# Graph attention, second layer: three gathered queues with running sums replaced by one merged queue summed by matmuls

### What does this kernel compute?

```python
h = jnp.maximum(_layernorm(x, axis=-1), 0.0)
x = x + neighbour_max(h, adj)          # max of h over the neighbours, 0 without neighbours
h = jnp.maximum(_layernorm(x, axis=-1), 0.0)
# graph attention layer:
h = h @ W
e = leaky_relu((h @ a_src)[:, None] + (h @ a_dst)[None, :], 0.2)
valid = (adj > 0) & (h.sum(axis=1) != 0)[None, :]
att = softmax(where(valid, e, -1e9), axis=1);  att = where(valid, att, 0.0)
L = valid.sum(axis=1);  top = att.max(axis=1)
attention = where(att >= 1e-4, att, 0.0) * L[:, None]
attention = where((top > 1e-4)[:, None], attention, 0.0)
x = x + elu(h + attention @ h)
```

### What was edited?

Layer 1 keeps its three queues, but its pads now read 128 zero rows (N + p for lane p) instead of one. During the accumulation of layer 1, VectorE also merges the three queues of a lane, without tile 0, into one sorted queue of 136 places (`merge_round`, `merged`) and turns the indices by 32x32 transposes, so that in layer 2 the places stand on the partitions. Layer 2 is then cut into 32 units (a unit: one lane of each of the four 32-lane quarters), gathered in four batches of 12, 12, 4 and 4 units, 4 gathers for each unit and one more for each 4 units, 136 in all. For each batch VectorE evaluates the softmax over all 136 places (`weights`), builds for each unit five 128x128 matrices that hold a place's weight in the column of its node (`spots`), and TensorE sums the rows by 160 matmuls in PSUM. The ends of layer 2 and their stores are gone; ELU and the output follow batch by batch in the turned order. The host turns every second tile of the node order round ("folded"), so the lanes' sums of neighbours differ less, and turns the output back.

```diff
-CAP1 = (44, 84, 48)
-ORDER = ((0, 1, 2), (1, 2, 0))
+ORDER = (0, 1, 2)
+KG, KE = 4, 8
+K1 = 32 * KG + KE
+QUAD = 32 // KE
+BATCH = (12, 12, 4, 4)
+KEEP = 102
+SBUFS = 4
...
-    t0 = nc.dram_tensor("h0_rows", [N + 1, F], f32, kind="Internal").ap()
-    t1 = nc.dram_tensor("h_rows", [N + 1, ROW], f32, kind="Internal").ap()
+    t0 = nc.dram_tensor("h0_rows", [N + P, F], f32, kind="Internal").ap()
+    t1 = nc.dram_tensor("h_rows", [N + P, ROW], f32, kind="Internal").ap()
+    x1d = nc.dram_tensor("x1_rows", [N, F], f32, kind="Internal").ap()
+    own0 = nc.dram_tensor("dense_rows", [P, F], f32, kind="Internal").ap()
...
+        PER = [n * KG + n // QUAD for n in BATCH]
+        BASE = [sum(PER[:k]) % KEEP for k in range(len(BATCH))]
...
+            sp.wait_ge(x1_ready, 1)
+            sp.dma_start(x1d.rearrange("(t p) f -> p t f", p=P), xs[:, :, :]).then_inc(x1_in, 16)
+            sp.wait_ge(own_ready, 1)
+            sp.dma_start(own0, y0).then_inc(own_in, 16)
+            for b in range(4):
+                sp.dma_start(hT[32 * b:32 * b + 32, :, :], h_turned[b, :, :, 0:F]).then_inc(hT_in, 16)
+            sp.wait_ge(x1_in, 16)
+            for b in range(4):
+                sp.dma_start(xT[32 * b:32 * b + 32, :, :], x1_turned[b]).then_inc(xT_in, 16)
+            sp.wait_ge(own_in, 16)
+            sp.wait_ge(hT_in, 16 * 4)
+            for b in range(4):
+                sp.dma_start(hT[32 * b:32 * b + 1, :, :], own_turned[b:b + 1]).then_inc(hT_in, 16)
+            for k in range(len(BATCH)):
+                us = slice(FIRST_UNIT[k], FIRST_UNIT[k + 1])
+                sp.wait_ge(elu["o"], FIRST_UNIT[k + 1] // 4)
+                for b in range(4):
+                    sp.dma_start(out_turned[b, :, us, :], oT[32 * b:32 * b + 32, us, :]).then_inc(elu["in"], 16)
+            sp.wait_ge(elu["in"], 16 * 4 * len(BATCH))
...
+            def gather_row(row, at, k):
+                gp.indirect_dma_start(rowsG[:, row, :], None, t1, bass.IndirectOffsetOnAxis(ap=at, axis=0),
+                                      bounds_check=None).then_inc(gath1[k], 16)
+            gp.wait_ge(t1_in, 16 * 8)
+            gp.wait_ge(l1_queue, 1)
+            gp.wait_ge(chunk_used, L0CH)
+            for k in range(len(BATCH)):
+                first, last = FIRST_UNIT[k], FIRST_UNIT[k + 1]
+                for u in range(first, last):
+                    for j in range(KG):
+                        row = row_of(u, j)
+                        before = [w for w in range(first) if row in [row_of(w, i) for i in range(KG + 1)]]
+                        if before:
+                            gp.wait_ge(unit_done, before[-1] + 1)
+                        gather_row(row, idxS[:, j, u:u + 1], k)
+                for q in range(first // QUAD, last // QUAD):
+                    row = row_of(q * QUAD, KG)
+                    before = [w for w in range(first) if row in [row_of(w, i) for i in range(KG + 1)]]
+                    if before:
+                        gp.wait_ge(unit_done, before[-1] + 1)
+                    gather_row(row, idxE[:, q:q + 1], k)
...
-            def weigh(g):
-                nth = ORDER[1].index(g)
-                act.wait_ge(exq, nth + 1)
-                c1 = CAP1[g]
-                nc.scalar.activation(qv[:, 4, 0:c1], qv[:, 4, 0:c1], ACT.Exp)
-                nc.scalar.activation(qv[:, 5, 0:c1], qv[:, 5, 0:c1], ACT.Exp).then_inc(exq_done, 1)
-                act.wait_ge(w_ready, nth + 1)
-                for e in range(c1):
-                    k = K1ST[g] + e
-                    if k >= 4:
-                        act.wait_ge(wg_used, k - 3)
-                    n = FIRST[1, g] + e // CH
-                    nc.scalar.activation(WG[:, k % 4, :], G[:, slot(n) * CH + e % CH, 0:F], ACT.Copy,
-                                         scale=wq[g][:, e:e + 1]).then_inc(wg_ready, 1)
+            def softmax_exps(k):
+                act.wait_ge(exq, k + 1)
+                nc.scalar.activation(qv[:, 4, :], qv[:, 4, :], ACT.Exp)
+                nc.scalar.activation(qv[:, 5, :], qv[:, 5, :], ACT.Exp).then_inc(exq_done, 1)
+            def elu_exps(q):
+                us = slice(4 * q, 4 * q + 4)
+                act.wait_ge(elu["z"], q + 1)
+                nc.scalar.activation(oT[:, us, :], hT[:, us, :], ACT.Relu, scale=-1.0).then_inc(elu["neg"], 1)
+                act.wait_ge(elu["neg"], q + 1)
+                nc.scalar.activation(oT[:, us, :], oT[:, us, :], ACT.Exp, scale=-1.0).then_inc(elu["ez"], 1)
...
+            for u in range(32):
+                for j in range(KG + 1):
+                    n = u * (KG + 1) + j
+                    pe.wait_ge(s_ready, n + 1)
+                    last = nc.tensor.matmul(units(u), SM[:, n % SBUFS, :], rowsG[:, row_of(u, j), 0:F],
+                                            start=j == 0, stop=j == KG)
+                    last.then_inc(s_used, 1)
+                pe.wait_ge(s_used, (u + 1) * (KG + 1))
+                pe.sem_inc(unit_done, 1)
...
-                inc(v.tensor_scalar(pad[:, 0:cap], q_, float(M8), float(2 * N), ALU.is_lt, ALU.mult))
+                kept = cat[:, sum(CAP[:g]):sum(CAP[:g + 1])]
+                done(v.tensor_scalar(qe[:, 0:cap], q_, float(M8 if g else TILE), None, ALU.is_ge))
+                done(v.scalar_tensor_tensor(kept, q_, float(T0G[g] * TILE), qe[:, 0:cap], ALU.add, ALU.mult))
+                inc(v.tensor_scalar(pad[:, 0:cap], q_, float(M8), padrow[:, 0:1], ALU.is_lt, ALU.mult))
                 done(v.tensor_copy(qi[:, 0:cap], q_))
                 inc(v.tensor_scalar(qn[:, 0:cap], qi[:, 0:cap], 2, N // 2 - 8, ALU.logical_shift_right, ALU.bitwise_and))
                 inc(v.tensor_scalar(qb[:, 0:cap], qi[:, 0:cap], 16, 7, ALU.bitwise_and, ALU.logical_shift_left))
                 done(v.tensor_scalar(idx[g][:, :], qi[:, 0:cap], 7, None, ALU.bitwise_and))
                 done(v.tensor_tensor(qn[:, 0:cap], qn[:, 0:cap], qb[:, 0:cap], ALU.bitwise_or))
                 done(v.tensor_tensor(idx[g][:, :], idx[g][:, :], qn[:, 0:cap], ALU.bitwise_or))
-                done(v.tensor_tensor(idx[g][:, :], idx[g][:, :], pad[:, 0:cap], ALU.add))
-                done(v.tensor_scalar(idx[g][:, :], idx[g][:, :], N, None, ALU.min))
...
+            def merge_round(step):
+                r, what = divmod(step, 2)
+                top = M[:, r * M8:(r + 1) * M8]
+                if what == 0:
+                    done(v.max(top, cat))
+                elif r + 1 < K1 // M8:
+                    done(v.match_replace(cat, top, cat, 0.0))
+            def flat(x):
+                return x[:, :, :].rearrange("p c u -> p (c u)")
+            def turned(out_, extra, x):
+                four = turn[:, 0, 0:32]
+                inc(v.transpose(out_, x[:, 0:32 * KG]))
+                done(v.tensor_copy(four.rearrange("p (r k) -> p r k", k=KE),
+                                   x[:, None, 32 * KG:K1].to_broadcast([P, QUAD, KE])))
+                done(v.transpose(extra, four))
...
+            MERGE = 2 * (K1 // M8)
             for n in range(BEHIND, L0CH):
+                for step in range(3 * (n - BEHIND), min(3 * (n - BEHIND) + 3, MERGE)):
+                    merge_round(step)
+                if n == BEHIND + -(-MERGE // 3):
+                    merged()
                 accumulate(n)
...
+            done(v.tensor_tensor(y0, HR[:, 0, 0:F], A[:, 0, :], ALU.add))
+            v.sem_inc(own_ready, 1)
+            done(v.memset(sqm, 0.0))
+            for t in range(1, NT):
+                done(v.tensor_scalar(qem, tfm, float(t), S[:, t:t + 1], ALU.is_equal, ALU.mult))
+                done(v.tensor_tensor(sqm, sqm, qem, ALU.add))
...
+            def weights(k):
+                D, VV, u, m, ex, exn, z, top = (qv[:, j, :] for j in range(8))
+                first, nb = FIRST_UNIT[k], BATCH[k]
+                v.wait_ge(gath1[k], 16 * PER[k])
+                for what, lane_ in ((0, D), (1, VV)):
+                    plain = turn[:, what, 0:32 * KG].rearrange("p (c u) -> p c u", u=32)[:, :, first:first + nb]
+                    extra = turn[:, what, 32 * KG:].rearrange("p (q r) -> p q r", r=QUAD)[:, first // QUAD:(first + nb) // QUAD, :]
+                    inc(v.tensor_copy(plain, rowsG[:, BASE[k]:BASE[k] + KG * nb, F + what].rearrange("p (c u) -> p c u", u=nb)))
+                    inc(v.tensor_copy(extra, rowsG[:, BASE[k] + KG * nb:BASE[k] + PER[k], F + what:F + what + 1]
+                                      .to_broadcast([P, nb // QUAD, QUAD])))
                 v.wait_ge(dve, own[0])
-                inc(v.scalar_tensor_tensor(VV, tf[g][:, 0:c1], float(T0G[g] == 0), VV, ALU.is_ge, ALU.mult))
-                done(v.tensor_tensor(u, D, sq[g], ALU.add))
-                inc(v.tensor_scalar(D, nq[g][:, :], -1.0, float(N), ALU.mult, ALU.add))
+                for what, lane_ in ((0, D), (1, VV)):
+                    inc(v.transpose(lane_[:, 0:32 * KG], turn[:, what, 0:32 * KG]))
```

(202 more changed lines are left out.)

111 lines of the change are left out of this document (63 added, 48 removed).

### What does the profiler show before the change?

The page is one execution under the profiler, slowest core; times in us unless marked ns, Lnnn a source line. Parts: engine busy times, 40 slices in busy tenths (PEclk is TensorE's granted clock), DMA queues, the critical chain, the costliest instruction groups (busy, mean ns, idle before and its releaser), DMA issues.

```text
span 722.9 us, 6451 instructions
## 1 busy us (share of the span) xinstructions
PE 179.6 (25%) x1430; PEld 149.2 (21%) x1430; DVE 494.0 (68%) x1698; ACT 250.5 (35%) x403; POOL 480.0 (66%) x479
## 2 busy tenths in 40 slices
PE   0415569753352343000000467006000000000000
PEld 0314356542241343000000457006000000000000
DVE  8898988988996569838622872973840488076488
ACT  2568947443243352000000351122000098036085
POOL 7300177778777777637777716887777777777773
PEclk9957585655555566555555679657655555555555
DMA  8979969999999999985567235111239558946255
GB/s 322 362 254 375 378 240 385 363 261 218 220 225 278 364 381 185 64 153 195 199 72 112 71 104 172 26 37 45 53 53 42 68 168 155 103 121 199 53 195 164
DMA packets 40729, 134.40 MB, mean 186 GB/s; under 512 B 9147, under 2 KB 21568, under 8 KB 36464
## 3 DMA queue, kind: packets, MB, share of 16 engines
q1 hardware_dynamic: 20442, 96.31, 34.8%
q0 software_dynamic: 14688, 30.29, 31.2%
q10 hardware_dynamic: 5564, 7.44, 2.8%
HBM read 101.73 MB, written 32.28 MB: 185 GB/s over the span
## 4 chain that ended last, share of the span: by engine, by line
DVE 30%; POOL 27%; DMA 20%; issue 14%; ACT 6%; PE 2%; ACTq 1%; DVEq 1%; SPq 0%; POOLq 0%; PEldq 0%
POOL gathered L379 26%; DMA arena<-in_adj_t 12%; DVE running L774 6%; DVE K L818 4%; DMA gathered<-h_rows,idx 4%; DMA running<-running 3%; DVE diag L728 2%; DVE Q L927 1%; ACT running L450 1%; PE ps L578 1%; ACT arena L426 1%; ACT arena L466 1%; DVE L_rest L929 1%; DVE st L1085 1%; DVE qv L847 1%
## 5 line engine op out<-in xcount | busy, mean ns | idle before, releaser
L379 POOL DMA_INDIRECT gathered<-h_rows,idx x396 | 394.0, 995 | 191.6 <-issue 118.8
L578 PE MATMUL ps<-diag,arena 128*128 128x128 f16 x1024 | 108.4, 293 | 137.2 <-ACT arena L426 61.8
L578 PEld LDWEIGHTS ps<-diag,arena 128*128 128x128 f16 x1024 | 95.3, 137 | 155.0 <-DVE K L818 78.0
L818 DVE MAX8 K<-ps 128x8 f32<-128x256 f32 x248 | 100.6, 420 | 30.7 <-PE ps L578 29.5
L426 ACT ACTIVATE arena<-arena 128x4096 f16<-128x4096 int32 x22 | 79.5, 3612 | 93.8 <-DMA arena<-in_adj_t 74.7
L774 DVE SCALAR_TENSOR_TENSOR running<-running,cont,gathered 128x128 f32<-128x128 f32 x217 | 75.0, 345 | 46.4 <-DMA gathered<-h_rows,idx 30.1
L393 POOL DMA_INDIRECT arena<-running,eidx x63 | 61.4, 975 | 31.0 <-issue 18.9
L540 ACT ACTIVATE arena<-gathered,arena 128x128 f32<-128x128 f32 x176 | 66.5, 400 | 19.4 <-DVEq L1209 15.8
L774 DVE SCALAR_TENSOR_TENSOR running<-running,cont,arena 128x128 f32<-128x128 f32 x173 | 61.1, 353 | 10.3 <-ACT arena L540 4.6
L497 ACT ACTIVATE sd<-mv,epsb 128x4 f32<-128x4 f32 x8 | 2.4, 297 | 137.6 <-DVEq L1090 137.6
L1176 DVE COPY qv<-gathered 128x8 f32<-128x8 f32 (+1 forms) x23 | 3.8, 199 | 67.7 <-DMA gathered<-h_rows,idx 67.4
(11 more groups left out here) (218 smaller groups left out, 442.8 us busy)
## 6 DMA issues: line engine op xcount, KB each, us to landing
arena<-in_adj_t SPq DMA_DIRECT2D x32, 2048.0 KB, 14.9
running<-running SPq DMA_DIRECT2D x38, 512.0 KB, 3.0
gathered<-h_rows,idx POOLq DMA_INDIRECT x396, 6.6
running<-running ACTq DMA_DIRECT2D x10, 512.0 KB, 21.6
h_rows<-arena SPq DMA_DIRECT2D x8, 260.0 KB, 3.2
h_rows<-running ACTq DMA_DIRECT2D x1, 2048.0 KB, 7.7
arena<-in_adj SPq DMA_DIRECT2D x1, 2048.0 KB, 10.1
out<-arena SPq DMA_DIRECT2D x8, 256.0 KB, 2.2
```

The lines of the kernel that those rows point to most:

```text
L379: gp.indirect_dma_start(G[:, slot(n) * CH + e, 0:wide], None, src, bass.IndirectOffsetOnAxis(ap=idx[g][:, c * CH + e:c * CH + e + 1], axis=0),
L578: last = nc.tensor.matmul(ps[0][:, bank, at:at + P], mask[s][:, col:col + P], diag[:, c, :], start=c < 2, stop=c >= 2)
L818: ins = v.max(K[:, t % 2, s * M8:(s + 1) * M8], ps[0][:, s // 2, s % 2 * 2 * P:(s % 2 + 1) * 2 * P])
```

### How fast was the old version?

| what | value |
|---|---|
| time, median of 3 (range) | 732.12 us (729.36 to 733.81) |
| the profiled execution's own time | 724.72 us |
| its span in the profile | 722.9 us |
| VectorE busy | 494.0 us, 68% |
| GpSimd busy | 480.0 us, 66% |
| ScalarE busy | 250.5 us, 35% |
| TensorE matmul busy | 179.6 us, 25% |
| DMA | 134.40 MB, mean 186 GB/s |

### Did it help?

Faster: a run takes 8.7% less time than it did.

The kernel after takes 667.71 us, median of 4 runs (667.03 to 669.01), against 731.96 us before; the ratio is 0.9127, with a 95% interval of 0.9095 to 0.9158. The forecast was 665 us.

A forecast was written before the change was run, and what follows sets the result against it. GpSimd's gather issues (1.25 us each) bound the kernel before, VectorE the tail after: second batch at 571 us, then softmaxes 42, matrices 30, five sums at 2, store 3, span 656 instead of 723; 665 us, range 635 to 698.

The forecast's parts named there:

- What bounds the second layer: Layer 2: GpSimd issues one indirect gather every 1.25 us, whatever it fetches; 207 gathers, about 259 us, become 136, 170 us.
- The start of the second layer: Layer 2 would start near 424 us, not 436.60, as GpSimd's 12.09 us wait for a store goes.
- The merge hidden in gaps: Layer 1: merging adds an estimated 25 us on VectorE, mostly hidden in gaps where it waited for gathers.
- The second batch: Layer 2: gather 102 lands near 571 us: 424 + 102 x 1.25 + 18 for stretched gathers + 2.
- The tail behind the second batch: After 571 us, on VectorE: softmaxes 42 us, 100 weight matrices with matmuls 30, five sums and ELU at 2, store 3.
- The rival: Tail: with four weight buffers each matrix pays a 1.1 us VectorE-TensorE round trip; 80 us more, 745 us; chance of slower 0.04.
- The sum: Whole kernel: the span ends near 656 us instead of 723, 67 us less, so 665 us measured.

### Why was the prediction right?

**The main cause.** The kernel fell from 732 to 667.7 us because GpSimd, which issues one indirect gather every 1.25 us and sets the pace of both layers, has less to issue and stops less. Two parts of the change do this. The merged queue needs 136 gathers in the second layer instead of 207 (176 rows and 31 ends): with the pads put back on one row, the kernel after still took 689.4 us, 5.4% under the kernel before, and its second layer lasted 251.4 us instead of 286.3. Spreading the pads over 128 rows took the kernel before, with nothing else changed, to 711.7 us, 2.4% under it; it removed a 12.1 us stop of GpSimd in the first layer. That these 5.4% come from the fewer issues, and not from another part of the change, is read from the traces: before, GpSimd issued through the second layer with no wait over 0.3 us from 436.60 to 712.65 us, and only 10.2 us came behind. No run changed the number of gathers in the kernel before.

- **What bounds the second layer** was read rightly: GpSimd's issues, not the landing of its gathers. With the pads spread and the three queues kept, 26 gathers of the second layer that had landed in 12.9 us landed in 2.5 us (the median of all 176 fell from 3.1 to 2.5 us), yet the second layer lasted 286.6 us, as before (286.3 us).

- **The start of the second layer** was forecast at 424 us and came at 416.61 us, from 436.60 us. The step was right in kind and too small. The forecast took the 12.09 us in which GpSimd waited for a store as the price of the crowding on the single pad row. With only the pads spread the start moved by 13.7 us, to 422.88 us. The other 6.3 us were overlooked. The change also drops two memsets that GpSimd ran before (its timeline before):

```profile
2.73 12.23 POOL L358 MEMSET gathered<- 128x14560 f32 x1 [0.16 <-POOL ident L354]
...
176.09 3.50 POOL L376 MEMSET gathered<- 6x4096 f32 x1
```

  The second stood between two gathers. GpSimd's first gather is issued at 82.58 us, where it was issued at 86.20 us before and at 85.69 us with only the pads spread; that the first memset is the reason for this was not tried by itself.

- **The merge hidden in gaps**: right. The rounds that sort the three queues into one took VectorE 14.1 us (25 us had been estimated for the whole merge, from no row of the trace). They stand between accumulations of the first layer, and GpSimd there issues without a stop from 82.58 us on.

- **The second batch** was forecast to land at 571 us and was taken up at 566.22 us, 149.6 us after the first gather where 147 were reckoned. Five gathers were stretched to 4 to 6 us while VectorE worked over 4096-element rows of the dense tile, as they were before the change. Three of them and the gather behind them, and VectorE's instructions beside them:

```profile
439.07 4.59 POOL L472 DMA_INDIRECT gathered<-h_rows,idxS  x1 [0.30 <-issue]
443.97 5.79 POOL L472 DMA_INDIRECT gathered<-h_rows,idxS  x1 [0.30 <-issue]
450.06 4.85 POOL L472 DMA_INDIRECT gathered<-h_rows,idxS  x1 [0.30 <-issue]
455.21 0.94 POOL L472 DMA_INDIRECT gathered<-h_rows,idxS  x1 [0.30 <-issue]
...
438.42 4.43 DVE L1267 SCALAR_TENSOR_TENSOR arena<-arena 128x4096 f32<-128x4096 f32 x1
442.88 4.42 DVE L1268 TENSOR_TENSOR arena<-arena 128x4096 f32<-128x4096 f32 x1
447.34 2.29 DVE L1269 TENSOR_SCALAR h_transposed<-arena 128x4096 f32<-128x4096 f32 x1
449.67 4.43 DVE L1270 TENSOR_TENSOR arena<-arena,h_transposed 128x4096 f32<-128x4096 f32 x1
454.13 4.42 DVE L1271 TENSOR_REDUCE dn<-arena 128x1 f32<-128x4096 f32 x1
```

  The Trainium skill, page "SBUF — State Buffer", section "SBUF: two separate sides", says that VectorE and GpSimd share a pair of ports which one instruction holds for its whole length, and that a VectorE instruction with two SBUF inputs takes it against a GpSimd operation that reads SBUF. These rows agree with it: the gathers beside the instructions with two inputs (SCALAR_TENSOR_TENSOR, TENSOR_TENSOR) take 4.6 to 5.8 us, the longest of them beside the TENSOR_SCALAR that follows as well; beside the TENSOR_REDUCE, which has one input and lasts 4.42 us, a gather takes 0.94 us.

- **The tail behind the second batch** was forecast at 85 us and measured 99.5 us; here terms were mis-sized. Read from VectorE's timeline: three softmaxes 15.1 + 14.8 + 14.8 = 44.6 us (42 forecast); 100 weight matrices with their matmuls 20.5 + 9.0 + 8.0 = 37.5 us (30 forecast); sums and ELU 11.4 us (10 forecast); from the last VectorE instruction to the end 5.9 us (3 forecast). The largest error is the matmul. The forecast read 8 records in 2.07 us as 8 matmuls of 0.26 us; but a 128x128 matmul of f32 leaves two records here, 320 for the 160 matmuls:

```profile
L785 PE MATMUL ps<-gathered,running 128*128 128x128 f32 x320 | 55.4, 331 | 111.1 <-DVE running L1363 107.2
```

  So a matmul on the slow clock is 0.52 us. The batches show both levels (windows after, the first two from the first batch, the others from the third; PE, PEld, DVE, ACT and POOL busy, granted clock, DMA share, GB/s):

```profile
527.00:538.00 11.00, 9.67 (x43) 8.71 (x44) 8.06 (x25) 0.00 (x0) 8.26 (x10) 0.56 0.25 55
538.00:555.00 17.00, 11.20 (x80) 9.58 (x78) 15.62 (x45) 3.78 (x6) 13.04 (x14) 0.96 0.25 52
...
622.00:628.00 6.00, 4.93 (x20) 4.42 (x20) 4.64 (x16) 0.00 (x0) 0.00 (x0) 0.50 0.00 0
628.00:632.00 4.00, 3.13 (x21) 2.76 (x20) 2.52 (x9) 0.00 (x0) 0.00 (x0) 0.89 0.00 0
```

  TensorE had been idle for 37.4 us through the first softmax and began near the 1.2 GHz level (0.56); a unit of five matrices then took 2.62 us (528.57 to 531.19 us), and from 538 us on, near the 2.4 GHz level (0.96), 1.54 us. Each batch begins anew on the slow clock behind its softmax: the first unit of each of the three batches in the tail kept TensorE busy for 2.52 us, a later one for 1.40 us. The 0.3 us forecast for a matrix is thus about its price at the fast level (1.54 us for five).

- **The rival**, a full round trip for each of the four weight buffers at 1.1 us (a price that stood on no row of the trace), did not come true: VectorE waited 7.9 us in all for a buffer to come free, and at most 0.6 us at once.

- **The sum** came near by errors that lean both ways, and that is luck. In the span the second layer started 7.4 us earlier than forecast, its second batch came 2.6 us later behind the first gather, and its tail was 14.5 us longer: 665.7 us against 656. In the time only 2.7 us of these 9.7 show (667.7 us against 665). The forecast took its 67 us off the median of 732 us, but the profiled execution of before, whose span of 722.9 us it started from, had taken only 724.7 us.

- **Where the gain of the issues went.** GpSimd's last issue comes 85.6 us sooner after its first, but the second layer is only 37.2 us shorter: VectorE's tail behind the last issue grew from 10.2 to 58.6 us. VectorE is the next limit: leaving out another 24 gathers, 30 us of issues, won 10.6 us, nearly the 11.22 us that VectorE had waited for the second batch. And the price of small batches is above all the softmax, which is worked out over all 136 places for each: with three batches (12, 12, 8) in place of four the kernel was 2.0% faster than the kernel after, 13.7 us, about one softmax of 14.8 us.

### What carries over to other kernels?

Where one engine issues at a fixed pace, count its issues and its stops; what lands sooner, or ends sooner on another engine, is won only where that engine had waited for it. Removing issues pays until the next engine is without a wait, and the wait that it still has bounds what further removals can win (here 11 us of wait, and 10.6 us won by leaving out 30 us of issues). When work is cut into batches, price what each batch repeats, and look at it behind the last transfer, where nothing hides it.

### What did the runs show of the hardware beyond that?

In the first layer, gathers of which many read one row of memory slow the other transfers beside them, which the forecast had priced too low: it took 12.1 us, and putting the pads of the kernel after back on one row lengthened its span by 21.5 us. With 128 pad rows in place of one in the kernel before, the median landing of the first layer's gathers fell from 12.8 to 3.1 us and that of the stores on ScalarE's queue from 21.6 to 9.5 us; with one pad row in the kernel after, they rose from 3.6 to 20.2 us and from 9.6 to 24.1 us. The loads of the adjacency matrix, issued by another queue, follow: 14.9 us before and 13.3 us with the pads spread, 11.6 us after and 14.4 us with one pad row there. The Trainium skill, page "DMA: Bandwidth & Descriptors", section "Issuing engines are not separate DMA queues", says that transfers of all queues run on the same 16 engines and interleave there. These medians agree with it. In the second layer the single pad row cost far less: the median landing was 3.1 us before and 2.5 us with the pads spread. Why the layers differ, and whether the crowding arises in the memory or in the DMA engines, was not tried.
